# Filter convolution on fp16 high and low parts, and weight maxima turned through TensorE

## The chip, the core and the metric

The kernel runs on one core of one Trainium2 chip. The metric is the device time of one execution in microseconds (us). One core has five engines that run their own instruction queues and wait for one another through semaphores: TensorE (PE, with its weight loads listed apart as PEld), VectorE (DVE), ScalarE (ACT), GpSimd (POOL) and SyncE (SP), which here only issues transfers.

## The reference

The reference is a small language-model tower for 64 sequences of 200 tokens with 64 features: embedding and layer norm, two layers of a frequency-domain filter with a feed-forward network, then an attention block and a mixture of eight experts. What matters here is the filter:

```python
x = item_emb[input_ids] + pos_emb[None, :, :]
x = _ln(x, ln0_w, ln0_b)
for l in range(L):                                   # L = 2
    f = jnp.fft.rfft(x, axis=1, norm='ortho')
    w = (cw[l, :, :, 0] + 1j * cw[l, :, :, 1])[None]
    y = jnp.fft.irfft(f * w, n=seq_len, axis=1, norm='ortho')
    x = _ln(y + x, fln_w[l], fln_b[l])
    h = jax.nn.gelu(jnp.einsum('bsh,hf->bsf', x, d1_w[l]) + d1_b[l], approximate=False)
    h = jnp.einsum('bsf,fh->bsh', h, d2_w[l]) + d2_b[l]
    x = _ln(h + x, iln_w[l], iln_b[l])
...
h = h + _L0_attn_ref(_layernorm(h, axis=-1), L0_attn_Wq, L0_attn_Wk, L0_attn_Wv, L0_attn_Wo)
h = h + _L0_ffn_ref(_layernorm(h, axis=-1), L0_ffn_Wr, L0_ffn_br, L0_ffn_ln_g, L0_ffn_ln_b, L0_ffn_W1, L0_ffn_b1, L0_ffn_W2, L0_ffn_b2)
```

Multiplying the spectrum by `w` is a circular convolution over the 200 positions, with a filter of its own for each of the 64 features.

## The kernel before

A sequence of 200 positions is cut into two halves of 100 (`S`), and the 128 halves (`TILES`) of the 64 sequences lie side by side: `X[s, tile, h]` holds position `s` on the partitions, then tile, then the 64 features, in fp32. The program is a row of blocks, each with its own instruction list per engine and a barrier between them.

**Preparation (line 188 on).** POOL gathers the embeddings with 100 indirect transfers, one for each token column `t` (L278). Into this row a step on the maxima is set: at `t == MAX_AT` (48) POOL waits for four partial maxima and reduces them over the partitions with `partition_all_reduce` (L283). DVE takes the tokens in eight steps (`STEPS`: five of 16 tokens, two of 8, one of 4), each through `centre` (add the positions, sum, subtract the mean) and `scale` (reciprocal root by three Newton rounds, then the product, L372, that writes `X`). Between the steps it prepares weights: the convolution kernels `KERN` from PSUM, the maxima `MXP` (L416) and, after `max_all`, the scaled fp16 high and low parts of the weights (L420 to L434). ACT squares what `centre` leaves (L304). At the end tokens 100 to 127, which lie on partitions and not on columns, are turned: SP writes them to DRAM when seven of the eight steps have been scaled (`n_norm`) and reads them back turned; the last four tokens go by four small transfers, two of them from ACT. The filters are stored to DRAM as fp32 and read back as overlapping windows `T[s, c, 0:200]`, four features at a time, with four buffers (`load_filter`, L141).

**Convolution (line 454 on), once a layer.** For each feature `h` PE runs two fp32 matmuls into the same PSUM columns: a filter block of 100 x 100 as weights, and as moving operand `X[0:S, :, h]`, 128 columns; the second with the halves of each sequence swapped. The profile lists each fp32 matmul as two MATMUL records. After four features DVE adds the bias and writes `Z` (L476).

**Feed-forward (line 486 on).** In layer 0 all 16 groups of 8 tiles go through a software pipeline: `pipelined(eng, count, unroll, stages)` takes a list of (stage, lag) for each engine, and at step s the engine runs, in the order of the list, each stage on group s - lag. In layer 0 the lists are:

```python
pipelined(dve, count, 2, [(scale_in, 1), (centre_in, 0), (residual, 3), (squares_in, 0),
                          (squares_out, 4), (centre_out, 3)])
pipelined(act, count, 2, [(square 0, 0), (affine, 1), (gelu, 1), (square 1, 3)])
pipelined(pool, count, 2, [(rstd 0, 0), (rstd 1, 4), (scale_out, 4)])
pipelined(pe, count, 2, [(transpose_in, 1), (down, 2), (transpose_out, 3), (up, 1)])
```

(the anonymous functions are written out by name here). "0" is the norm at the entry, which needs `centre_in`, ACT's square, `squares_in` (L523), POOL's `rstd 0` (L602 and L604) and `scale_in` (L529); "1" is the norm at the exit, which ends with POOL's `scale_out` (L609), the write of `X`. In layer 1 only two groups go through this block; the other 14 run within the attention block.

**Attention (line 749 on) and experts (line 1206 on)** follow and take the rest of the time.

## Time and profile before

| quantity | value |
| --- | --- |
| three runs | 1556.40, 1556.65 and 1556.91 us; median 1556.65 |
| profiled execution, first to last instruction | 1554.3 us |
| preparation, until the first convolution matmul | 181.2 us |
| convolution of layer 0 | 181.2 to 238.7 us |
| feed-forward of layer 0 | 238.7 to 354.1 us |
| convolution of layer 1 | 354.1 to 411.6 us |
| two groups of feed-forward of layer 1 | 411.6 to 442 us |
| attention with the rest of that feed-forward, then the experts | 442 to 1554.3 us |

The profiled execution spans 1554.3 us, 2.35 us less than the median of the runs; that difference is taken to stay. The engines' busy shares over the whole span say little, since each block has a limit of its own. The times of the blocks are read from the first and last instruction of their lines in the timeline.

### The profile page before, as it was taken

To read this page: it belongs to the slowest core of one execution; us is meant where nothing else is said; L and a number is where in the kernel's file an instruction comes from. 1 tells how busy PE (TensorE), PEld (TensorE's weight loads), DVE (VectorE), ACT (ScalarE), POOL (GpSimd) and SP (SyncE) were. 2 spreads that over 40 slices of the span, in tenths; PEclk is the share of its full clock that TensorE was granted. 3 is DMA by queue.
4 is the path that set the end of the run, shared out by engine and by line. 5 is a ranking of instruction groups with operands and counts; after the bars stand their busy time and mean duration, and the time that the engine had idled before them with its cause. 6 is when DMAs were issued, how large, how long until landed. Compare 5 with 4: busy or idle time off the path is not lost. (4 is left out here: it accounts for less than half of the span.)

```text
span 1554.3 us, 26977 instructions
## 1 busy us (share of the span) xinstructions
PE 1301.0 (84%) x9184; PEld 777.7 (50%) x9184; DVE 951.4 (61%) x1807; ACT 888.0 (57%) x1530; POOL 566.0 (36%) x613
## 2 busy tenths in 40 slices
PE   0220395988759999999999999999899999999997
PEld 0120383447526666666666666666444444444443
DVE  1265324972356666666666666665677777777774
ACT  1010003760137777777777777776677777777775
POOL 5647201980011122222222222211454564555553
PEclk9999997998869999999999999999899999999999
DMA  3611221002000000000000000000000000000000
GB/s 58 126 31 23 68 77 33 1 0 75 25 0 1 1 1 0 0 0 0 0 0 0 0 0 0 0 1 1 1 11 7 6 11 5 5 11 5 11 5 11
DMA packets 55686, 23.84 MB, mean 15 GB/s; under 512 B 37945, under 2 KB 53727, under 8 KB 55583
## 3 DMA queue, kind: packets, MB, share of 16 engines
q1 hardware_dynamic: 52355, 19.92, 5.7%
q0 software_dynamic: 3200, 3.28, 1.0%
q8 instruction: 29, 0.48, 0.1%
q14 instruction: 18, 0.15, 0.0%
q10 hardware_dynamic: 84, 0.01, 0.0%
HBM read 19.06 MB, written 4.12 MB: 15 GB/s over the span
## 5 line engine op out<-in xcount | busy, mean ns | idle before, releaser
L1411 ACT ACTIVATE m_G<-m_PH,B1S,SC 128x400 f32<-128x400 f32 x512 | 309.3, 689 | 69.9 <-PE m_PH L1454 69.9
L1015 ACT ACTIVATE a_AT<-a_PS,SC 100x800 f32<-100x800 f32 x256 | 237.4, 927 | 82.7 <-PE a_PS L1123 80.1
L1137 PE MATMUL a_PO<-a_AT,a_U 100*64 100x200 f32 x2048 | 228.7, 344 | 0.2 <-ACT a_AT L1015 0.2
L843 DVE TENSOR_TENSOR a_TS<-a_PTT,a_TS 64x400 f16<-64x400 f32 x256 | 146.4, 572 | 102.5 <-ACT a_TS L994 97.7
L1122 PE MATMUL a_PS<-a_TS,a_H 128*100 128x200 f16 x1024 | 200.8, 254 | 0.0
L1123 PE MATMUL a_PS<-a_TS,a_L 128*100 128x200 f16 x1024 | 196.3, 250 | 0.0
L1469 PE MATMUL m_PY<-m_G,W2S 128*64 128x400 f32 x1024 | 194.6, 502 | 0.0
L1373 POOL TENSOR_TENSOR m_ACC<-m_ACC,m_YW 128x400 f32<-128x400 f32 x112 | 115.6, 1032 | 157.3 <-DVE m_YW L1312 157.3
L1453 PE MATMUL m_PH<-m_H,W1S 128*128 128x400 f16 x512 | 172.5, 337 | 0.0
L1454 PE MATMUL m_PH<-m_L,W1S 128*128 128x400 f16 x512 | 171.7, 335 | 0.0
L1137 PEld LDWEIGHTS a_PO<-a_AT,a_U 100*64 100x64 f32 x2048 | 126.6, 136 | 84.3 <-issue 49.5
L994 ACT CAST a_TS<-a_PTT 64x400 f16<-64x400 f32 x256 | 124.1, 485 | 70.8 <-PE a_PTT L1081 67.7
L942 POOL TENSOR_TENSOR a_RS<-a_SS,EPS_L 100x4 f32<-100x4 f32 x32 | 6.5, 202 | 428.2 <-DVE a_SS L819 428.2
L466 PE MATMUL YP<-X,T 100*100 100x128 f32 x256 | 78.7, 396 | 98.4 <-PEq L146 92.1
L1122 PEld LDWEIGHTS a_PS<-a_TS,a_H 128*100 128x100 f16 x1024 | 128.0, 125 | 44.5 <-issue 28.2
L835 DVE COPY a_U<-a_PU 100x512 f32<-100x512 f32 x128 | 88.4, 691 | 74.3 <-PE a_PU L1073 72.8
L1123 PEld LDWEIGHTS a_PS<-a_TS,a_L 128*100 128x100 f16 x1024 | 128.3, 125 | 8.6 <-issue 2.9
L1312 DVE SCALAR_TENSOR_TENSOR m_YW<-m_PY,B2S,m_WBS 128x400 f32<-128x400 f32 x128 | 81.1, 634 | 65.3 <-PE m_PY L1469 50.1
L278 POOL DMA_INDIRECT X<-in_L_tok_item_emb_dram,IDX x100 | 104.1, 1041 | 39.8 <-issue 30.1
L578 ACT ACTIVATE f_SQ<-f_CEN 100x512 f32<-100x512 f32 x36 | 21.2, 622 | 157.5 <-DVE f_CEN L517 157.5
L466 PEld LDWEIGHTS YP<-X,T 100*100 100x100 f32 x256 | 48.2, 191 | 106.9 <-issue 98.9
L1469 PEld LDWEIGHTS m_PY<-m_G,W2S 128*64 128x64 f32 x1024 | 72.2, 137 | 54.2 <-issue 50.5
(211 smaller groups left out, 2269.8 us busy)
## 6 DMA issues: line engine op xcount, KB each, us to landing
T<-kernels_dram SPq DMA_DIRECT2D x32, 312.5 KB
out_dram<-m_OUT SPq DMA_DIRECT2D x16, 200.0 KB
X<-in_L_tok_item_emb_dram,IDX POOLq DMA_INDIRECT x100, 2.5
W1N<-in_L_ffn_W_dram SPq DMA_DIRECT2D x2, 512.0 KB
POS<-in_L_tok_pos_emb_dram SPq DMA_DIRECT2D x2, 350.0 KB
turn_dram<-X SPq DMA_DIRECT2D x1, 672.0 KB
X<-turn_dram SPq DMA_DIRECT2D x1, 672.0 KB
W1R<-in_L_ffn_W_dram SPq DMA_DIRECT2D x1, 512.0 KB
```

What stands on the lines that cost most here:

```text
L466: nc.tensor.matmul(yp, T[b][:, c, 0:S], xh, start=True, stop=False)
L843: nc.vector.tensor_tensor(ts[other, h % 2, :], PTT[own, 0:NC], ts[own, h % 2, :], ALU.subtract).then_inc(sem("a_tlow"), 1)
L994: nc.scalar.copy(TS[h // 2 % 2][own, h % 2, :], PTT[own, 0:NC]).then_inc(sem("a_tcast"), 1)
L1015: nc.scalar.activation(AT[k][:], PS[k][0:S, :, 0:NC], ACT.Tanh, scale=SC[0:S, 0:1]).then_inc(sem("a_tanh"), 1)
L1122: nc.tensor.matmul(o, H2[b][:, cols], q, start=True, stop=False)
L1123: last = nc.tensor.matmul(o, L2[b][:, cols], q, start=False, stop=True)
L1137: last = nc.tensor.matmul(PO[bb * HID:(bb + 1) * HID, 0:SEQ], U[b][:, 2 * bb + jc, h, :], AT[h % 2][:, bb, jc * SEQ:(jc + 1) * SEQ], start ...
L1373: nc.gpsimd.tensor_tensor(ACC[b][:], ACC[b][:], YW[e % 2][:], ALU.add).then_inc(sem("m_acc"), 1)
L1411: nc.scalar.activation(G[e % 2][:, k, c, :], PH[i][:, 0:NC], ACT.Gelu, bias=B1S[:, e, c:c + 1], scale=SC[:, 2:3]).then_inc(sem("m_gelu"), 1)
L1453: nc.tensor.matmul(PH[i][:, 0:NC], w, EH2[b][:, k, :], start=True, stop=False)
L1454: nc.tensor.matmul(PH[i][:, 0:NC], w, EL2[b][:, k, :], start=False, stop=True).then_inc(sem("m_h"), 1)
L1469: last = nc.tensor.matmul(PY[k * HID:(k + 1) * HID, 0:NC], W2S[:, e, c, :], G[e % 2][:, k, c, :], start=(c == 0), stop=(c == 1))
```

## The change

The convolution now reads its input and its filter as pairs of fp16 numbers, high part and low part, that share the 4 bytes of one fp32 number. All four products are formed: for each feature, two positions of the halves, two parts of the filter and two of the input make eight fp16 matmuls in place of two fp32 ones. The filters are divided by their largest value first, and the product is multiplied by it again where DVE writes `Z`. The input pairs lie in a new tile `XP`; its high part is a copy by ACT, its low part a subtraction by DVE, for each of the eight token steps and for each of the 16 groups of layer 0's feed-forward. The maxima go through a transposition on PE, a reduction on DVE and a matmul with a diagonal matrix that spreads them over the partitions again, and POOL's row of gathers has no other instruction in it. The filters' own maxima are two more of them, so that the filters are stored only after `max_all`. `U` and `fG` of the attention block lie in `XP` now.

```diff
@@ preparation @@
             def turn_tokens(eng, half):
-                eng.wait_ge(sem("n_norm"), NSTEPS)
+                eng.wait_ge(sem("n_low"), NSTEPS)
...
-                sp.wait_ge(sem("n_norm"), NSTEPS - 1)
-                sp.dma_start(turn_dram[:, most, :], X[S:TILES, most, :]).then_inc(sem("put"), 16)
+                sp.wait_ge(sem("n_low"), NSTEPS - 1)
+                sp.dma_start(turn_dram[:, most, :], XP[S:TILES, most, :]).then_inc(sem("put"), 16)
...
-                    if t == MAX_AT:
-                        pool.wait_ge(sem("maxima"), 4)
-                        nc.gpsimd.partition_all_reduce(MX[:], MXP[:], P, RMAX).then_inc(sem("max_all"), 1)
...
+                def token_high(g):
+                    t, n = STEPS[g]
+                    act.wait_ge(sem("n_norm"), g + 1)
+                    nc.scalar.copy(XP16[:, t:t + n, 0, :], CEN[g % 2][:, 0:n]).then_inc(sem("n_high"), 1)
...
+                    if g > 0:
+                        token_high(g - 1)
+                token_high(NSTEPS - 1)
                 turn_tokens(act, 1)
...
+                pe.wait_ge(sem("maxima"), NMAX)
+                nc.tensor.transpose(MXT, MXP[:], EYE[:]).then_inc(sem("max_turned"), 1)
+                pe.wait_ge(sem("max_diag"), 1)
+                nc.tensor.matmul(MXB, ONES[:], MDIAG[:], start=True, stop=True).then_inc(sem("max_all"), 1)
...
-                    v.tensor_tensor(X[:, t:t + n, :], CEN[b][:, 0:n], rs.unsqueeze(2).broadcast_to([P, n, HID]),
+                    v.tensor_tensor(CEN[b][:, 0:n], CEN[b][:, 0:n], rs.unsqueeze(2).broadcast_to([P, n, HID]),
                                     ALU.mult).then_inc(sem("n_norm"), 1)
+                def low(g, b):
+                    t, n = STEPS[g]
+                    dve.wait_ge(sem("n_high"), g + 1)
+                    nc.vector.tensor_tensor(XP16[:, t:t + n, 1, :], CEN[b][:, 0:n], XP16[:, t:t + n, 0, :],
+                                            ALU.subtract).then_inc(sem("n_low"), 1)
...
+                    if g > 1:
+                        low(g - 2, g % 2)
                     centre(g, g % 2)
...
+                for l in range(LAYERS):
+                    link(nc.vector.tensor_scalar(KERN[:, l, :], KERN[:, l, :], INV[0:HID, 4 + l:5 + l], None, ALU.mult))
+                    link(nc.vector.tensor_copy(KP16[:, l, :, 0], KERN[:, l, :]))
+                    nc.vector.tensor_tensor(KP16[:, l, :, 1], KERN[:, l, :], KP16[:, l, :, 0],
+                                            ALU.subtract).then_inc(sem("kernel_ready"), 1)
...
+                low(NSTEPS - 2, NSTEPS % 2)
+                low(NSTEPS - 1, (NSTEPS - 1) % 2)
@@ convolution @@
-                            xh = X[0:S, :, h]
-
-                            swap = xh.rearrange("s (b u) -> s b u", u=2)[:, :, ::-1]
+                            filt = T[b][:, c, :].bitcast(F16).rearrange("s (n k) -> s n k", k=2)
                             yp = YP[b][:, c, :]
-                            nc.tensor.matmul(yp, T[b][:, c, 0:S], xh, start=True, stop=False)
-                            last = nc.tensor.matmul(yp, T[b][:, c, S:], swap, start=False, stop=True)
+                            for swap in range(2):
+                                for k in range(2):
+                                    w = filt[:, swap * S:(swap + 1) * S, k]
+                                    for j in range(2):
+                                        xh = XP16[0:S, :, j, h]
+                                        if swap:
+                                            xh = xh.rearrange("s (b u) -> s b u", u=2)[:, :, ::-1]
+                                        last = nc.tensor.matmul(yp, w, xh, start=(swap + k + j == 0), stop=(swap + k + j == 3))
@@ feed-forward, layer 0 @@
+                    def low_out(g, b):
+                        dve.wait_ge(sem("f_high"), g + 1)
+                        nc.vector.tensor_tensor(XP16[0:S, ds(g * GT, GT), 1, :], XO[b][:], XP16[0:S, ds(g * GT, GT), 0, :],
+                                                ALU.subtract).then_inc(sem("f_low"), 1)
...
-                                                  (squares_out, 4), (centre_out, 3)])
+                                                  (squares_out, 4), (centre_out, 3), (low_out, 5)])
...
+                    def high_out(g, b):
+                        act.wait_ge(sem("f_norm1"), gb + g + 1)
+                        nc.scalar.copy(XP16[0:S, ds(g * GT, GT), 0, :], XO[b][:]).then_inc(sem("f_high"), 1)
...
-                                               (gelu, 1), (lambda g, b: square(1, g, b), 2 if last_layer else 3)])
+                                               (gelu, 1), (lambda g, b: square(1, g, b), 2 if last_layer else 3)]
+                              + ([] if last_layer else [(high_out, 4)]))
...
-                        nc.gpsimd.tensor_tensor(X[0:S, ds(g * GT, GT), :], CEN[b][:, 1],
+                        if late(g):
+                            pool.wait_ge(sem("f_low"), g - 1)
+                        nc.gpsimd.tensor_tensor(XO[b][:], CEN[b][:, 1],
```

On PE, at the head of the first convolution, stands for the first four features (in the kernel before, 8 matmuls on tile `T0`):

```order
L466 MATMUL YP0_0<-X,T0 100x128 [waits filter_loaded0]
L467 MATMUL YP0_0<-X,T0 100x128
L466 MATMUL YP0_0<-X,T0 100x128
L467 MATMUL YP0_0<-X,T0 100x128
L466 MATMUL YP0_0<-X,T0 100x128
```

and in the changed kernel, where 32 matmuls stand on each of the four tiles, ahead of them the two that turn and spread the maxima:

```order
L349 MATMUL PB<-EYE,MXP 6x128 [waits maxima]
L351 MATMUL PB<-MDIAG,ONES 128x6 [waits max_diag]
L148 UNCONDITIONAL_BRANCH
L495 UNCONDITIONAL_BRANCH [waits barrier_Pool_Activation_PE_DVE_SP_release]
L512 MATMUL YP0_0<-XP,T0 100x128 [waits filter_loaded0]
L512 MATMUL YP0_0<-XP,T0 100x128 x31
```

So the number of matmuls grows from 8 to 32 for four features, on 128 columns each as before.

On ACT, in the loop of layer 0's feed-forward, before, from the last gelu of one step to the first of the next:

```order
L593 ACTIVATE f_G0_1<-f_PH0_3,D1B 128x400 [waits f_h]
L578 ACTIVATE f_SQ0_1<-f_CEN0_1 100x512 [waits f_cen1]
L577 REGISTER_ALU
L578 ACTIVATE f_SQ0_1<-f_CEN0_1 100x512 [waits f_cen0]
L584 ACTIVATE f_XT0_0<-f_PT0,FB,FW 128x400 [waits f_r,f_xt]
```

and in the changed kernel, where `XO` is what POOL's `scale_out` writes:

```order
L644 ACTIVATE f_G0_1<-f_PH0_3,D1B 128x400 [waits f_h]
L629 ACTIVATE f_SQ0_1<-f_CEN0_1 100x512 [waits f_cen1]
L647 REGISTER_ALU
L648 ISA [waits f_norm1]
L648 COPY XP<-f_XO0_0 100x8x64
L628 REGISTER_ALU
L629 ACTIVATE f_SQ0_1<-f_CEN0_1 100x512 [waits f_cen0]
L635 ACTIVATE f_XT0_0<-f_PT0,FB,FW 128x400 [waits f_r,f_xt]
```

The copy of group s - 4, which waits for POOL, now stands between the two squares, ahead of the entry square and the affine step of the next pipeline step.

On DVE, in the preparation, from the last maximum to the weights, before:

```order
L416 TENSOR_REDUCE MXP<-WRN 128x1
L345 TENSOR_TENSOR X<-X,POS 128x1024 [waits pos_filled,gathered5,gathered4]
L347 TENSOR_REDUCE n_SUM<-X 128x16 [waits pos_added]
...
L372 TENSOR_TENSOR X<-n_CEN,n_RS 128x1024 [waits n_newton]
L420 TENSOR_SCALAR MX<-MX 128x4 [waits max_all]
```

and in the changed kernel:

```order
L447 TENSOR_REDUCE MXP<-WRN 128x1
L449 TENSOR_REDUCE MROW<-PB 6x1 [waits max_turned]
L450 TENSOR_SCALAR MDIAG<-EYE,MROW 6x6 [waits prepared]
L400 TENSOR_TENSOR XP<-n_CEN,XP 128x16x64 [waits n_high]
L367 TENSOR_TENSOR X<-X,POS 128x1024 [waits pos_filled,gathered5,gathered4]
...
L394 TENSOR_TENSOR n_CEN<-n_CEN,n_RS 128x1024 [waits n_newton]
L454 TENSOR_SCALAR MX<-PB 128x6 [waits max_all]
```

Two small operations stand ahead of the token step, and each token step from the third on begins with the low part of the step two before it.

## Rows read from the trace of the kernel before

**Rows 1.** The page: the span.
```profile
span 1554.3 us, 26977 instructions
```

**Rows 2.** Windows (stretch, its length, busy us of each engine, PE clock, DMA share, GB/s).
```profile
181.20:238.70 57.50, 56.15 (x256) 47.57 (x256) 16.30 (x16) 0.00 (x0) 0.00 (x0) 0.99 0.22 68
```

**Rows 3.** Timeline, PE, second convolution (start us, us, engine, line, operation, shapes, count).
```profile
354.65 0.61 PE L467 MATMUL YP<-X,T 100*100 100x128 f32 x2
355.08 0.62 PE L466 MATMUL YP<-X,T 100*100 100x128 f32 x2
...
385.21 0.61 PE L467 MATMUL YP<-X,T 100*100 100x128 f32 x2
385.65 0.62 PE L466 MATMUL YP<-X,T 100*100 100x128 f32 x2
```

**Rows 4.** Windows within that convolution, around the rise of the granted clock.
```profile
355.00:358.00 3.00, 3.00 (x16) 3.00 (x15) 0.08 (x1) 0.00 (x0) 0.00 (x0) 0.50 0.02 5
362.00:365.00 3.00, 3.00 (x16) 2.50 (x15) 0.53 (x2) 0.00 (x0) 0.00 (x0) 1.00 0.35 107
```

**Rows 5.** Timeline, PE: contiguous moving operands, in fp32 and in fp16.
```profile
338.99 2.85 PE L633 MATMUL f_PH<-f_XT,D1Z 128*128 128x400 f32 x8
...
1511.38 0.19 PE L1436 MATMUL m_PT<-WRS,m_H 128*100 128x8 f16 x1
...
1512.03 0.33 PE L1453 MATMUL m_PH<-m_H,W1S 128*128 128x400 f16 x1
1512.20 0.33 PE L1454 MATMUL m_PH<-m_L,W1S 128*128 128x400 f16 x1
```

**Rows 6.** Groups by line, DVE, preparation (count, busy us, mean ns, idle before).
```profile
L433 DVE TENSOR_REDUCE BSUM<-BN 128x64 f32<-128x512 f32 x1 | 1.0, 1012 | 0.0
...
L416 DVE TENSOR_REDUCE MXP<-AN 128x1 f32<-128x512 f32 x1 | 0.7, 682 | 0.0
```

**Rows 7.** Timeline, POOL, preparation: the reduction among the gathers.
```profile
92.90 1.24 POOL L283 PARTITION_ALL_REDUCE MX<-MXP  x1 [21.49 <-DVE MXP L416]
94.34 1.19 POOL L278 DMA_INDIRECT X<-in_L_tok_item_emb_dram,IDX  x1 [0.19 <-issue]
```

**Rows 8.** Timeline, end of the preparation: token steps on DVE, turn, first matmul.
```profile
92.69 1.21 DVE L345 TENSOR_TENSOR X<-X,POS 128x1024 f32<-128x1024 f32 x1
...
118.57 1.29 DVE L345 TENSOR_TENSOR X<-X,POS 128x1024 f32<-128x1024 f32 x1 [6.49 <-DMA X<-in_L_tok_item_emb_dram,IDX]
...
140.28 1.23 DVE L345 TENSOR_TENSOR X<-X,POS 128x1024 f32<-128x1024 f32 x1 [8.54 <-DMA X<-in_L_tok_item_emb_dram,IDX]
...
152.19 0.69 DVE L345 TENSOR_TENSOR X<-X,POS 128x512 f32<-128x512 f32 x1 [2.25 <-DMA X<-in_L_tok_item_emb_dram,IDX]
...
162.86 0.69 DVE L345 TENSOR_TENSOR X<-X,POS 128x512 f32<-128x512 f32 x1 [4.19 <-DMA X<-in_L_tok_item_emb_dram,IDX]
...
169.42 0.32 SPq L263 DMA_DIRECT2D turn_dram<-X  x1
...
174.13 2.16 ACTq L194 DMA_DIRECT2D X<-X  x2
...
181.25 0.72 PE L466 MATMUL YP<-X,T 100*100 100x128 f32 x2 [92.14 <-PEq L146]
```

**Rows 9.** Timeline, one step of layer 0's feed-forward on ACT, POOL and DVE.
```profile
298.05 1.14 ACT L578 ACTIVATE f_SQ<-f_CEN 100x512 f32<-100x512 f32 x2
...
298.82 1.04 POOL L609 TENSOR_TENSOR X<-f_CEN,f_RS 100x512 f32 x1 [0.20 <-POOL f_RS L604]
299.98 0.20 POOL L602 TENSOR_TENSOR f_RS<-f_SS,EPS_T 100x8 f32<-100x8 f32 x1
...
301.86 0.20 POOL L602 TENSOR_TENSOR f_RS<-f_SS,EPS_T 100x8 f32<-100x8 f32 x1
...
304.40 1.04 POOL L609 TENSOR_TENSOR X<-f_CEN,f_RS 100x512 f32 x1 [0.20 <-POOL f_RS L604]
...
299.22 1.28 DVE L523 TENSOR_REDUCE f_SS<-f_SQ 100x8 f32<-100x512 f32 x2 [0.23 <-ACT f_SQ L578]
```

More of the change, by code:

```diff
@@ L11 @@
 AX_X = mybir.AxisListType.X
-RMAX = bass.bass_isa.ReduceOp.max
 BATCH = 64
@@ L30 @@
 AHEAD = 2
+NMAX = 4 + LAYERS
 NBIN = SEQ // 2 + 1
@@ L156, in build @@
             KERN = sb(st, "KERN", [HID, LAYERS, LAGS])
+            KPAIR = X[0:HID, S + 16:TILES, :].rearrange("h t d -> h (t d)")[:, 0:LAYERS * LAGS].rearrange("h (l n) -> h l n", l=LAYERS)
+            KP16 = KPAIR.bitcast(F16).rearrange("h l (n k) -> h l n k", k=2)
+            ONES = sb(st, "ONES", [NMAX, P])
+            MROW = sb(st, "MROW", [NMAX, 1])
+            MDIAG = sb(st, "MDIAG", [NMAX, NMAX])
             WX = sb(st, "WX", [HID, 3, HEADS * HID])
@@ L172, in build @@
             BP_ = pb(st, "BP_", [P, HEADS, HID])
-            B1P = pb(st, "B1P", [P, EXPERTS, 2])
+            PB = pb(st, "PB", [P, 512])
+            B1P = PB[:, 0:2 * EXPERTS].rearrange("p (e c) -> p e c", c=2)
+            MXT = PB[0:NMAX, 128:128 + P]
+            MXB = PB[:, 256:256 + NMAX]
             LOADS = {}
@@ L183, in build @@
             NEWTON = 3 + 3 * ROOTS
-            SUM, CEN, SQ = ([sb(st, f"n_{n}{i}", shape) for i in range(2)] for n, shape in
-                            (("SUM", [P, NT]), ("CEN", [P, NT, HID]), ("SQ", [P, NT, HID])))
+            SUM, CEN = ([sb(st, f"n_{n}{i}", shape) for i in range(2)] for n, shape in
+                        (("SUM", [P, NT]), ("CEN", [P, NT, HID])))
+            SQ = [X[:, S:S + NT, :], sb(st, "n_SQ1", [P, NT, HID])[:]]
             SS, RS, RT = (sb(st, f"n_{n}", [P, NT]) for n in ("SS", "RS", "RT"))
@@ L416, in _ @@
                     nc.vector.reduce_max(MXP[:, i:i + 1], w, AX_X, apply_absolute_value=True).then_inc(sem("maxima"), 1)
-                for g in range(2, MAX_AT // NT):
+                dve.wait_ge(sem("max_turned"), 1)
+                link(nc.vector.reduce_max(MROW[:], MXT, AX_X))
+                nc.vector.tensor_scalar(MDIAG[:], EYE[0:NMAX, 0:NMAX], MROW[:], None, ALU.mult).then_inc(sem("max_diag"), 1)
+                for g in range(2, MAX_AT):
                     tokens(g)
                 dve.wait_ge(sem("max_all"), 1)
-                link(nc.vector.tensor_scalar(MX[:], MX[:], 1e-30, None, ALU.max))
+                link(nc.vector.tensor_scalar(MX[:], MXB, 1e-30, None, ALU.max))
                 nc.vector.tensor_copy(SC[:, 2:4], MX[:, 2:4])
@@ L434, in _ @@
                 nc.vector.tensor_scalar(BSUM[:], BSUM[:], 0.5, None, ALU.mult)
-                for g in range(MAX_AT // NT, NSTEPS):
+                for g in range(MAX_AT, NSTEPS):
                     tokens(g)
+                low(NSTEPS - 2, NSTEPS % 2)
+                low(NSTEPS - 1, (NSTEPS - 1) % 2)
         Z = sb(zs, "Z", [P, TILES, HID])
@@ L495, in build @@
                 HB = two("f_HB", [S, GT, HID])
+                XO = two("f_XO", [S, GT, HID])
                 PT = pb(st, f"f_PT{l}", [P, 512])
@@ L754, in build @@
             H2, L2 = two("a_H2", [P, NC], F16), two("a_L2", [P, NC], F16)
-            U = two("a_U", [S, PT_, HEADS, HID])
+            U = [XP[0:S, i * PT_ * HEADS:(i + 1) * PT_ * HEADS, :].rearrange("s (t h) d -> s t h d", h=HEADS) for i in range(2)]
             TS = two("a_TS", [P, 2, NC], F16)
```

31 lines of the change are left out of this document (18 added, 13 removed).

## The prediction, as it was made

> **What bounds the kernel now.** I read the windows of each block first, then the timeline of PE in the convolutions, of POOL and DVE in the preparation, and of ACT, POOL and DVE in the feed-forward of layer 0. The change touches these three; attention and experts, some 1110 of the 1554.3 us [rows 1], keep their instructions.
>
> In the convolution PE is the bound: it is busy 56.15 of 57.5 us and DVE only 16.30 [rows 2]. One fp32 matmul, which is two records, begins every 0.437 us, and 128 of them take 55.9 us. The reader should look at that pace under both clocks: at 354.65 and 355.08 the granted clock is 0.50 (1.2 GHz), at 385.21 and 385.65 it is full (2.4 GHz, as at 362 to 365), and the pace is 0.43 to 0.44 both times [rows 3, 4]. A stream that was held by the array or its weight loads would have become faster. Where the moving operand is contiguous, eight fp32 records of 400 columns take 2.85 us, 0.356 each and 0.89 ns a column [rows 5]; here it is 0.437 / 2 / 128 = 1.71 ns. What differs is that `X[0:S, :, h]` steps over 64 numbers, 256 bytes, from one column to the next. VectorE shows the same price in another place: the sum over 512 numbers takes 1012 ns where they are read 256 bytes apart, and 682 ns where they are neighbours [rows 6]. Neighbouring numbers cost VectorE 1.23 us for 1024 and 0.69 for 512 [rows 8], so 1.05 ns each and 0.15 us of start-up; a distant one costs (1012 - 150) / 512 = 1.68 ns. Two engines of different clocks agree on about 1.7 ns for each fp32 number fetched with a long stride. So the convolution is bound by fetches.
>
> In the preparation POOL's gathers are the bound from 92.9 on: POOL sat 21.49 us before the reduction over the partitions [rows 7], and DVE then waits for gathers four times, 6.49 + 8.54 + 2.25 + 4.19 = 21.5 us [rows 8].
>
> **Convolution.** It is 512 fp16 matmuls a layer in place of 128 fp32 ones (256 records). Each is on 128 columns that lie 256 bytes apart, as before, since high and low part sit where the fp32 number sat. The trace has no fp16 operand with a long stride, so I bound the price. From below: with contiguous operands an fp16 matmul of 400 columns begins every 0.17 us, 0.42 ns a column, 54 ns for 128; and with 8 columns fourteen matmuls on 100-column weights begin in 0.65 us, 46 ns each, so the weights fit behind it [rows 5]. 512 x 0.054 = 28 us a layer. From above: a fetch costs 1.71 ns whatever its width, 218 ns a matmul, 512 x 0.218 = 111.8 us. Between: the fp32 record reads every column twice, once for each half of its number, at 0.85 ns, and fp16 reads it once: 109 ns, 55.9 us, no change. I take the upper end. The record of fp32 has one operand of 128 numbers, and the VectorE sum, which certainly reads each number once, pays the same 1.7 ns. The change then doubles the count of fetched columns: +55.9 us a layer, **+111.8 us**. The weights, 4 bytes apart, are 4 to a stretch of 16 bytes; 100 of them have 218 ns to load. DVE's write of `Z` (16 in a layer, 16.30 us in all [rows 2]) and the filter loads (DMA share 0.22) hide more easily than before.
>
> The Trainium skill, "SBUF — State Buffer", section "Door 1: The DMA port swizzle", says that SBUF has 16-byte lines and that an access pays when it goes to a new line. By that rule fp16 numbers 256 bytes apart pay for each, as fp32 numbers do, and this speaks for one price per fetch and against the lower bound.
>
> **Preparation.** Without the wait POOL issues its last 51 gathers 21.5 + 1.4 us earlier; a gather takes about 1.25 us of POOL, so even with several us lost to collisions they stay ahead of DVE, which becomes the bound. From 92.69 to the transfer at 169.42 are 76.7 us, of which 21.5 idle: 55.3 us of work. Into this chain come: the turn of the maxima, two handoffs to PE and two small operations, 1.1 us; six operations of 64 x 300 on the filters, each under the 0.68 us of the 512-wide sum, 2.7 us; the low parts `low(0)` to `low(4)` at the 1.23 us of L345 on 1024 numbers, 6.2 us, and `low(5)` and `low(6)` at 0.7 us each [rows 6, 8]. The transfer now waits for `low(6)`, and that stands behind the last token step, which ran to 174.1, where ACT's transfers start: +4.8 us. Sum: 55.3 + 1.1 + 2.7 + 6.2 + 1.4 + 4.8 = 71.5, so the transfer starts at 164.2 and not at 169.4, and the first matmul, 11.8 us behind it [rows 8], at 176.0: **-5.2 us**. The high parts on ACT (1.1 us each) are done while DVE does the next root. The filters are stored some 35 us later than before, at about 107 us, still 65 us ahead of their use. Bounds: 0 if collisions with the gathers take it, -9 if the additions are hidden.
>
> **Feed-forward of layer 0.** One step of the pipeline takes 304.40 - 298.82 = 5.58 us [rows 9]. Added are `low_out` on DVE (0.7 us) and `high_out` on ACT (0.6 us). What they cost is decided by a wait: in step s ACT waits for POOL's `scale_out(s-4)` before `high_out(s-4)`, and behind this waiting copy are queued `square(0, s+1)` and `affine(s)`. But POOL's next step begins with `rstd(0, s+1)`, which needs that square. So POOL's step can't start until ACT has come back: handoff 0.04, copy 0.57, square 0.62, handoff 0.03, from DVE's `squares_in` to POOL's start 299.98 - 299.22 = 0.76, first root 301.86 - 299.98 = 1.88, second root 304.40 - 301.86 = 2.54, `scale_out` 1.04 [rows 9]: 7.48 us. Before, this ring was open, for the entry square, the second of the two from 298.05 on, came at about 298.6, ahead of `scale_out` at 298.82. The second root is 0.66 longer than the first, and DVE's two-operand product `f_XN` runs beside it; `low_out` is a second of that kind, for which I add 0.4: 7.9 us. The ring holds from step 4 to 14, 11 steps: 11 x (7.9 - 5.58) = 25.5 us. The last groups pay 4 us more: `affine(15)` behind a copy (1.8), two `low_out` ahead of the last residual (1.2), and copy and `low_out` behind the last `scale_out` (1.3). Together **+29.5 us**. Bounds: 11 x 0.6 + 1.3 = 8 if only DVE's work counts, 11 x (8.3 - 5.58) + 5 = 35.
>
> **Sum.** 1554.3 + 111.8 - 5.2 + 29.5 = 1690.4 us for the profiled execution, and with the 2.35 us by which the median lies above it, 1693 us.
>
> **Rivals.** (1) *One fetch of 0.85 ns per half number.* For it speaks that 0.85 ns is one fetch per cycle of 1.2 GHz; against it VectorE, which would have to fetch twice too. Convolution unchanged: 1693 - 111.8 = 1581. (2) *The faster side: fp32 was what was slow.* If the long stride costs an fp16 operand nothing, as it cost nothing that the rows of contiguous fp16 would show, eight matmuls of 54 ns take 0.43 us where two fp32 take 0.87, 28 us a layer less: 1693 - 111.8 - 56 = 1525. If loads and columns add up, 46 + 54 = 100 ns, it is 51 us a layer, 5 less than before, and 1571. It decides the sign from about 86 ns a matmul down, for then the two convolutions give back the 24 us of the other parts. Against it stands the pace that the clock didn't move [rows 3, 4]. (3) *The ring doesn't close.* Then layer 0's feed-forward costs 8 us and the time is 1671; against it stands the order of ACT's list.
>
> The Trainium skill, "TensorE: Matmul & The Clock Gate", section "Back-to-back issue gap", gives about 81 ns for each pair of weight load and matmul of 128 columns in a stream. By that 512 of them take 41.5 us a layer, an estimate, and the time would be 1552: rival (2) at a middle price.
>
> **Chances.** Forecast with one price per fetch, 0.66 (rival (3) is 0.08 of these); rival (1) 0.16; rival (2) 0.12; a price between those of (1) and the forecast 0.06. The forecast's own range is 1671 to 1704; that alone holds 0.64, and to reach 8 in 10 the range must take in rival (1) and the bounds of its other terms: 1572 to 1704. A measurement of this kernel can tell 0.2%, 3.1 us, from no change: faster 0.09 (three quarters of rival (2)), same 0.01, slower 0.90.
>
> **What the profile would show.** Convolution: records of L512 with starts 0.218 us apart at full clock (0.109 in rival (1), 0.054 to 0.1 in rival (2)), and DVE's writes of `Z` 7.0 us apart. Preparation: POOL's gathers without a gap, DVE without waits for gathers after 93 us, the turning transfer at 164 us. Feed-forward: `scale_out` every 7.9 us, ACT idle on POOL before each copy to `XP`, DVE idle before `squares_in`. I am wrong at the largest term if the distance of records isn't near 0.218, and at the second if ACT never waits for POOL.

## The result, and the profile after

| quantity | before | after |
| --- | --- | --- |
| median of the runs | 1556.53 us (1554.53 to 1556.91) | 1683.47 us (1682.17 to 1684.45) |
| ratio | | 1.0815, 95% interval 1.08 to 1.083 |
| profiled execution | 1554.3 us [rows 1] | 1680.7 us |

The profiled executions differ by 126.4 us. Put side by side by the starts of the blocks, that is:

| stretch | before | after | difference | predicted |
| --- | --- | --- | --- | --- |
| start to the first convolution matmul | 181.25 | 174.78 | -6.5 | -5.2 |
| convolution of layer 0, to DVE's first sum behind it | 57.52 | 113.35 | +55.8 | +55.9 |
| feed-forward of layer 0, to the next convolution matmul | 115.35 | 135.91 | +20.6 | +29.5 |
| convolution of layer 1 | 57.52 | 113.35 | +55.8 | +55.9 |
| all that follows | 1142.6 | 1143.3 | +0.7 | 0 |

The page of the changed kernel answers to rows 1 with its span, and lists the convolution's matmuls among the costliest groups (columns: count, busy us, mean ns of one, idle before):

```profile
span 1680.7 us, 28090 instructions
...
L512 PE MATMUL YP<-XP,T 100*100 100x128 f16 x1024 | 223.8, 395 | 87.3 <-PEq L148 79.7
```

The windows of the two convolutions in the changed kernel (columns as in rows 2) are the answer to rows 2 to 4:

```profile
174.70:286.60 111.90, 111.82 (x512) 92.16 (x512) 16.40 (x15) 0.00 (x0) 0.00 (x0) 1.00 0.12 35
424.00:536.00 112.00, 111.92 (x512) 92.15 (x512) 16.41 (x16) 0.00 (x0) 0.00 (x0) 0.50 0.11 35
```

512 matmuls take 111.8 us and 111.9 us, 0.218 us each. The 1.00 of the first window is not a reading of the clock: this trace has no clock entry before 299.4 us, and a stretch without one is printed as 1.00. The run `open_ring`, described below, has the same instructions up to that point, and its trace has the entries. Its first convolution:

```profile
173.00:285.00 112.00, 111.82 (x512) 92.17 (x512) 16.40 (x15) 0.00 (x0) 0.00 (x0) 0.50 0.11 35
```

So the first convolution most likely ran at 0.50 (1.2 GHz) as the second did, and these two windows do not compare the two levels of the clock. That the array isn't the bound here is shown by the run of strides below: fp16 matmuls on 128 neighbouring columns take 107 ns each at 0.50, half of 218.

The end of the preparation, on the timeline of the changed kernel (start us, us, engine, line, operation, count, idle before and its releaser), answers to rows 7 and 8:

```profile
73.01 3.59 POOL L289 DMA_INDIRECT X<-in_L_tok_item_emb_dram,IDX  x1 [0.30 <-issue]
...
92.11 0.94 POOL L289 DMA_INDIRECT X<-in_L_tok_item_emb_dram,IDX  x1 [0.30 <-issue]
...
162.51 1.02 DVE L400 TENSOR_TENSOR XP<-n_CEN,XP 128x512 f16<-128x512 f32 x2
...
163.29 0.32 SPq L274 DMA_DIRECT2D turn_dram<-XP  x1
163.56 3.68 ACTq L205 DMA_DIRECT2D XP<-XP  x2
...
174.78 0.41 PE L512 MATMUL YP<-XP,T 100*100 100x128 f16 x1 [79.65 <-PEq L148]
```

The gathers run on between 71 and 93 us, where POOL had sat for 21.49 us, the turning transfer starts at 163.3, and the last two low parts on DVE stand right ahead of it.

One step of layer 0's feed-forward in the changed kernel, the answer to rows 9:

```profile
341.28 1.04 POOL L667 TENSOR_TENSOR f_XO<-f_CEN,f_RS 100x512 f32<-100x512 f32 x1 [0.16 <-POOL f_RS L660]
...
342.45 0.62 ACT L648 CAST XP<-f_XO 100x512 f32 x1 [0.17 <-POOL f_XO L667]
...
342.98 0.62 ACT L629 ACTIVATE f_SQ<-f_CEN 100x512 f32<-100x512 f32 x1
...
343.63 1.28 DVE L569 TENSOR_REDUCE f_SS<-f_SQ 100x8 f32<-100x512 f32 x2 [2.14 <-ACT f_SQ L629]
...
344.40 0.20 POOL L658 TENSOR_TENSOR f_RS<-f_SS,EPS_T 100x8 f32<-100x8 f32 x1 [2.08 <-DVE f_SS L569]
...
346.28 0.62 POOL L658 TENSOR_TENSOR f_RS<-f_SS,EPS_T 100x8 f32<-100x8 f32 x1
...
349.10 1.04 POOL L667 TENSOR_TENSOR f_XO<-f_CEN,f_RS 100x512 f32<-100x512 f32 x1 [0.16 <-POOL f_RS L660]
```

The reader can go round the ring: POOL's product, ACT's copy that waited for it, the entry square behind the copy, DVE's sum that waited 2.14 us for the square, and POOL, which waited 2.08 us for the sum. One turn is 349.10 - 341.28 = 7.82 us; from the first to the twelfth `scale_out` (318.09 to 403.83) it is 7.79 in the mean.

One thing was not in the prediction. In the kernel before and in the changed one, POOL's first operation of this feed-forward:

```profile
249.27 0.19 POOL L602 TENSOR_TENSOR f_RS<-f_SS,EPS_T 100x8 f32<-100x8 f32 x1 [82.21 <-issue]
```

```profile
291.01 0.20 POOL L658 TENSOR_TENSOR f_RS<-f_SS,EPS_T 100x8 f32<-100x8 f32 x1 [142.31 <-DVE f_SS L569]
```

DVE's first sum of the block is at 238.77 and at 288.13. So POOL started 10.50 us into the block before, and 2.88 us after. The first row names "issue" as what ended the idle time, the second DVE's sum: before, POOL was late for a reason of its own.

### The profile page after: what moved, and what is told of

It is laid out like the page before. It is cut to its first block and busy times, and to the rows that moved or that the text cites. A ratio compares the mean times of both kernels' runs of the same rounds, so it can differ in the third digit from the quotient of the medians.

```text
span 1680.7 us, 28090 instructions
## 1 busy us (share of the span) xinstructions
PE 1423.6 (85%) x9699; PEld 869.6 (52%) x9699; DVE 973.1 (58%) x1843; ACT 905.1 (54%) x1554; POOL 573.6 (34%) x612
## 5 line engine op out<-in xcount | busy, mean ns | idle before, releaser
L512 PE MATMUL YP<-XP,T 100*100 100x128 f16 x1024 | 223.8, 395 | 87.3 <-PEq L148 79.7
L512 PEld LDWEIGHTS YP<-XP,T 100*100 100x100 f16 x1024 | 184.3, 180 | 126.5 <-issue 87.7
L1195 PE MATMUL a_PO<-a_AT,XP 100*64 100x200 f32 x2048 | 228.7, 344 | 0.0
L1195 PEld LDWEIGHTS a_PO<-a_AT,XP 100*64 100x64 f32 x2048 | 126.5, 136 | 84.0 <-issue 49.2
L521 DVE SCALAR_TENSOR_TENSOR Z<-YP,MX,CBIAS 100x512 f32<-100x512 f32 x32 | 35.0, 1092 | 202.7 <-PE YP L512 202.7
L1180 PEld LDWEIGHTS a_PS<-a_TS,a_H 128*100 128x100 f16 x1024 | 128.2, 125 | 44.5 <-issue 28.2
L893 DVE COPY XP<-a_PU 100x512 f32<-100x512 f32 x128 | 88.4, 691 | 74.2 <-PE a_PU L1131 72.7
L289 POOL DMA_INDIRECT X<-in_L_tok_item_emb_dram,IDX x100 | 108.3, 1083 | 40.0 <-issue 30.2
L658 POOL TENSOR_TENSOR f_RS<-f_SS,EPS_T 100x8 f32<-100x8 f32 x36 | 12.1, 337 | 320.6 <-DVE f_SS L569 320.6
```

The source lines that it names most:

```text
L512: last = nc.tensor.matmul(yp, w, xh, start=(swap + k + j == 0), stop=(swap + k + j == 3))
L1180: nc.tensor.matmul(o, H2[b][:, cols], q, start=True, stop=False)
L1195: last = nc.tensor.matmul(PO[bb * HID:(bb + 1) * HID, 0:SEQ], U[b][:, 2 * bb + jc, h, :], AT[h % 2][:, bb, jc * SEQ:(jc + 1) * SEQ], start ...
```

## Experiments

**The ring opened.** On ACT the copy moves to lag 5 and ahead of the step's other work but the entry square (names written out as in the section on the kernel):

```diff
-pipelined(act, count, 2, [(square 0, 0), (affine, 1), (gelu, 1), (square 1, 3), (high_out, 4)])
+pipelined(act, count, 2, [(square 0, 0), (high_out, 5), (affine, 1), (gelu, 1), (square 1, 3)])
```

> The changed kernel with one edit: on ACT, `high_out` of layer 0's feed-forward runs with lag 5 and directly behind the entry square, no longer with lag 4 at the end of the list; by then POOL's `scale_out` of that group is a whole step old, so ACT does not wait for it ahead of the next entry square. Theory of the ring (ACT waits for POOL, and POOL's next step waits for the square queued behind): one step falls from 7.8 us to about 6.2 (5.56 of the kernel before plus the 0.6 to 0.7 us of `low_out` on DVE), 11 steps, 1683.5 - 18 = 1665.5 us. Rival, that it is the added work and the two-operand operations of DVE and POOL side by side: one step stays at 7.8 us and the time within 2 us of 1683.5.

Measured: 1664.99 us, ratio to before 1.0695 (1.0677 to 1.0713). Its timeline, one step:

```profile
329.26 1.04 POOL L667 TENSOR_TENSOR f_XO<-f_CEN,f_RS 100x512 f32<-100x512 f32 x1 [0.16 <-POOL f_RS L660]
329.75 1.28 DVE L569 TENSOR_REDUCE f_SS<-f_SQ 100x8 f32<-100x512 f32 x2 [0.27 <-ACT f_SQ L629]
...
330.51 0.20 POOL L658 TENSOR_TENSOR f_RS<-f_SS,EPS_T 100x8 f32<-100x8 f32 x1 [0.20 <-DVE f_SS L569]
...
335.21 1.04 POOL L667 TENSOR_TENSOR f_XO<-f_CEN,f_RS 100x512 f32<-100x512 f32 x1 [0.16 <-POOL f_RS L660]
```

DVE now has its square during `scale_out`, and POOL waits 0.20 us for DVE where it waited 2.08. It is the order that does this: the copy still waits for POOL, 7.8 us in nine waits over the block, so the expectation that it would find a product a whole step old did not come true. But the entry square no longer stands behind that wait. Eleven steps take 385.82 - 316.77 = 69.05 us, 6.28 each, and the feed-forward of layer 0 is 16.5 us shorter. The rest of the 18.5 us is 1.6 us of earlier first matmul and the scatter between executions. That shows the ring: the same work in another order is worth 11 x 1.5 us.

**The maxima alone.** The kernel before, whose convolution and feed-forward stay as they were, with only this part of the change:

```diff
-                    if t == MAX_AT:
-                        pool.wait_ge(sem("maxima"), 4)
-                        nc.gpsimd.partition_all_reduce(MX[:], MXP[:], P, RMAX).then_inc(sem("max_all"), 1)
...
+                nc.tensor.transpose(MXT, MXP[:], EYE[:]).then_inc(sem("max_turned"), 1)
+                pe.wait_ge(sem("max_diag"), 1)
+                nc.tensor.matmul(MXB, ONES[:], MDIAG[:], start=True, stop=True).then_inc(sem("max_all"), 1)
```

> The kernel before with the maxima alone taken over TensorE (transpose, maximum of the rows, diagonal, product with ones) and the gathers of POOL without the step between them; the convolution stays fp32 on `X`, with one output copy. Theory: the gathers run through and stay ahead of DVE, DVE loses its four waits on gathers (21.5 us) and pays 1.1 us for the turn of the maxima; the last gather is issued about 18 us earlier, the first convolution matmul starts near 163 and not at 181.25, and the time is 1556.5 - 18 = 1538 us. Rival, that gathers and DVE's operations slow one another when they run side by side: half of it comes back, 1547 us. Rival, that DVE's own chain is the bound all along: under 2 us of gain.

Measured: 1528.66 us, ratio 0.9816 (0.9799 to 0.9832), 28 us less and not 18. Its timeline:

```profile
159.78 0.50 PE L477 MATMUL YP<-X,T 100*100 100x128 f32 x1 [67.00 <-PEq L146]
...
220.19 0.20 POOL L613 TENSOR_TENSOR f_RS<-f_SS,EPS_T 100x8 f32<-100x8 f32 x1 [74.87 <-DVE f_SS L534]
```

The first convolution matmul comes 21.5 us earlier than at 181.25 (expected: 18). The feed-forward starts at 217.31, so POOL is there after 2.88 us again, where it took 10.50: 7.6 us more. Both parts are of the size that the profile after showed, and here nothing but the way of the maxima was changed. (The two parts add to 29 us; what follows the second convolution took 2.5 us longer in this profiled execution.)

**Filter loads out of the way.** In the block of layer 0's feed-forward SP issues four filter loads at once. One wait more in the kernel before:

```diff
+                        sp.wait_ge(sem("f_rs0"), gb + 1)
                         for g in range(NBUF):
                             load_filter(sp, l + 1, g)
```

> The kernel before with one wait more: SP issues the four filter loads of layer 1 (312.5 KB each) only when POOL has made the first root of layer 0's feed-forward. In the trace of before POOL starts its first operation there 10.5 us after the block begins with no wait shown, in the changed kernel 2.9 us after. Theory: POOL waits for its own instructions, which come by a DMA queue (q14) behind the four loads, and in the changed kernel it happened to have them already; with the loads out of the way POOL starts about 3 us after the block, and the time is 1556.5 - 7.5 = 1549 us. Rival, that the instructions take that long whatever else is on the queues, or that POOL is slow to start for another reason: no change, 1556.5 us.

Measured: 1553.62 us, ratio 0.9975 (0.9963 to 0.9986).

```profile
246.49 0.19 POOL L603 TENSOR_TENSOR f_RS<-f_SS,EPS_T 100x8 f32<-100x8 f32 x1 [79.55 <-issue]
```

POOL starts 7.7 us after the block, for 10.5. The theory was right for 2.8 of the 7.6 us only: the loads lengthen the delay, they don't make it. Nor is it the packet of queue q14 that the expectation had POOL wait for: this trace has none on that queue from 238 to 250 us, and one from 250 to 256 us, when POOL had started. The delay needed another cause.

**The price of a stride, by itself.** The changed kernel with other matmuls in the two convolution blocks, a pattern for each of the 16 groups. It leaves out the convolution itself, so its output is not that of the kernel. From its edit (the patterns of the fp16 layer):

```diff
+                                pats = [(ws, F2[:, 0:128 * k:k]) for k in (1, 2, 4, 8, 16, 32, 64, 128)]
+                                pats += [(wc, F2[:, 0:128 * k:k]) for k in (1, 8, 128)]
+                                pats += [(wc, runs(F2, n, 128)) for n in (2, 4, 8, 16)]
...
+                            for i in range(times):
+                                last = nc.tensor.matmul(yp, w, xh, start=(i == 0), stop=(i == times - 1))
```

> A measurement of the disputed price. It is the changed kernel with other matmuls in place of the convolution's, so the filters are not applied and the output is not that of the reference. In layer 0 each of the 16 groups has 32 fp16 matmuls of 128 columns with one pattern of the moving operand: steps of 2, 4, 8, 16, 32, 64, 128 and 256 bytes with the filter as weights at 4-byte steps, then 2, 16 and 256 bytes with neighbouring weights, then runs of 2, 4, 8 and 16 neighbouring numbers every 256 bytes, then steps of 24 bytes. In layer 1 each group has 16 fp32 matmuls: steps of 4 to 256 bytes, runs of 2, 4 and 8 every 256 bytes, swapped pairs at 256 bytes, 48 bytes, and then 32-column weights with near and far columns in fp32 and fp16. Theory of the fetch: 218 ns a record at 256 bytes in fp16 and in fp32, with either kind of weights; about 54 ns (fp16) and 114 ns (fp32) for neighbouring numbers; runs of 2 halve the price of the distance if it is paid per jump. Rival, that weights at 4-byte steps or the count of matmuls are what costs 218 ns: neighbouring columns stay near 218 with those weights, and neighbouring weights change it. Rival, that only some distances collide: 24 or 48 bytes differ from 16 and 32 or 64 by more than their place between them.

One execution, whose time of 1627.82 us says nothing here. The distance between the starts of records of 128 columns, median of the 16 or 32 of each group, in ns:

| moving operand | fp16 | fp32 |
| --- | --- | --- |
| neighbours | 107 (clock 0.50) | 213 (clock 0.51) |
| every 4 bytes | 107, then 56 from 179.8 us on | as above |
| every 8 bytes | 116 | 113 |
| every 16 bytes | 227 | 227 |
| every 32 bytes | 233 | 234 |
| every 64 bytes | 217 | 218 |
| every 128 bytes | 219 | 219 |
| every 256 bytes | 219; with neighbouring weights 217 | 218; in swapped pairs 218 |
| runs of 2 neighbours every 256 bytes | 111 | 110 |
| runs of 4 | 57 | 109 |
| runs of 8 | 56 | 109 |

The windows of some of these stretches, first in fp16 (8 and 256 bytes, neighbours, 256 bytes with neighbouring weights, runs of 2), then in fp32 (neighbours, 8, 16 and 256 bytes, runs of 2):

```profile
180.62:184.20 3.58, 3.58 (x34) 3.58 (x33) 1.11 (x1) 0.00 (x0) 0.00 (x0) 1.00 0.29 92
...
213.00:219.80 6.80, 6.80 (x33) 5.58 (x32) 1.07 (x1) 0.00 (x0) 0.00 (x0) 0.50 0.16 49
220.00:223.30 3.30, 3.30 (x33) 3.29 (x32) 1.08 (x1) 0.00 (x0) 0.00 (x0) 0.50 0.32 97
...
230.70:237.40 6.70, 6.70 (x32) 5.56 (x31) 1.08 (x1) 0.00 (x0) 0.00 (x0) 0.50 0.16 48
237.60:241.00 3.40, 3.40 (x32) 3.38 (x31) 1.08 (x1) 0.00 (x0) 0.00 (x0) 0.50 0.32 98
```

```profile
391.90:398.40 6.50, 6.50 (x31) 6.50 (x32) 0.00 (x0) 0.00 (x0) 0.00 (x0) 0.51 0.01 3
398.50:402.00 3.50, 3.50 (x33) 3.50 (x32) 1.12 (x1) 0.00 (x0) 0.00 (x0) 1.00 0.30 91
402.20:409.20 7.00, 7.00 (x33) 5.79 (x32) 1.11 (x1) 0.00 (x0) 0.00 (x0) 0.95 0.14 46
...
430.90:437.70 6.80, 6.80 (x33) 5.69 (x32) 1.08 (x1) 0.00 (x0) 0.00 (x0) 1.00 0.14 47
437.90:441.30 3.40, 3.40 (x32) 3.39 (x31) 1.08 (x1) 0.00 (x0) 0.00 (x0) 1.00 0.31 94
```

(A window counts the records at its edges too, so its count runs up to two high.)

Three things are to be read. First, at 256 bytes the price is the same for fp16 (at clock 0.50) and fp32 (at 1.00), and for either kind of weights. For fp16 by itself, the clock fell in the middle of two groups: in the steps of 16 bytes at 186.6 us, and in a group of 256 bytes with weights of 32 columns at 476.7 us. PE alone, ahead of each fall and behind it (length, busy and count, clock, DMA share, GB/s):

```profile
184.40:186.50 2.10, 2.10 (x11) 1.00 0.32 97
186.70:191.00 4.30, 4.30 (x21) 0.50 0.05 16
475.00:476.60 1.60, 1.60 (x9) 1.00 0.00 0
476.80:478.30 1.50, 1.50 (x9) 0.50 0.00 0
```

The starts lie 227 ns apart on both sides of the first fall and 217 ns on both sides of the second: the clock makes no difference.

Second, the price is not paid per number. 128 numbers in 64 pairs take 111 and 110 ns, 128 single ones 218. These two rows don't show that 64 jumps cost 1.7 ns each like the 128, since neighbours take about as long there: fp16 107 ns at clock 0.50, fp32 109 ns at 1.00 (the run with near columns in fp32, below). What shows it are the fp16 steps of 8 bytes, which hold 64 stretches of 16 bytes: 116 ns, right behind records of 56 ns, so 1.8 ns for each stretch.

Third, where the price comes to light depends on the type. In fp16, whose neighbours take 56 ns, it does between 4 and 8 bytes: 116 ns with two numbers to 16 bytes, 227 with one. In fp32, whose neighbours take 109 ns at the full clock, two numbers to 16 bytes are hidden at 113 ns, and one is not, at 227.

The rival on weights is out; with weights of 32 columns fp32 also takes 218 ns far apart. The rival on collisions is out as the main cause: steps of 24 bytes in fp16 and of 48 in fp32 cost 227 and 226, among the others. A rest stays: 32 bytes cost 16 ns more than 64, which nothing here explains. The first fp16 group and half of the second run at 107 ns, the rest of the second at 56. The trace's first clock entry begins at 179.8 us, just where the pace changes; the stretch ahead of it has none.

The Trainium skill, "SBUF — State Buffer", section "Door 1: The DMA port swizzle", speaks of 16-byte lines and of at least two hits on a line for the full bandwidth. In fp32 the trace agrees: 113 ns at two numbers to 16 bytes, 227 at one. In fp16 it does not: two numbers to 16 bytes take 116 ns where neighbours take 56, so there two hits are not enough.

**Three products.** The changed kernel without low part times low part:

```diff
-                                    for j in range(2):
+                                    for j in range(2 - k):
```

> The changed kernel without the product of low part and low part, so 384 fp16 matmuls a layer and not 512; the columns stay 256 bytes apart. Theory of one price per fetched column, 218 ns a matmul: 384 x 0.218 = 83.7 us a layer for 111.8, 2 x 28 us less, 1683.5 - 56 = 1627.5 us. Rival, that something beside PE (DVE's write of `Z`, the filter loads) sets the pace of a group: under 10 us less.

Measured: 1629.00 us, ratio 1.0466 (1.0448 to 1.0483), 1.5 us from what was expected. Windows of its convolutions:

```profile
174.74:258.40 83.66, 83.66 (x384) 69.06 (x384) 16.32 (x15) 0.00 (x0) 0.00 (x0) 1.00 0.15 46
396.03:479.70 83.67, 83.67 (x384) 69.05 (x384) 16.31 (x15) 0.00 (x0) 0.00 (x0) 0.50 0.15 46
```

The time goes with the number of matmuls, 0.218 us each. (This trace, too, has no clock entry in the first window; its first begins at 271.5 us.)

**Near columns in fp32.** The kernel before, with a copy by ACT, which is idle in this block, to a layout in which a feature's columns are neighbours:

```diff
+                @block.scalar
+                def _(act):
+                    for g in range(CSTEPS):
+                        if g >= NBUF:
+                            act.wait_ge(sem("conv_mm"), cb + g - NBUF + 1)
+                        nc.scalar.copy(XC[g % NBUF][:], X[0:S, :, g * CH:(g + 1) * CH].rearrange("s t c -> s c t")
+                                       ).then_inc(sem("turned_x"), 1)
...
+                        pe.wait_ge(sem("turned_x"), cb + g + 1)
...
-                            xh = X[0:S, :, h]
+                            xh = XC[b][:, c, :]
```

> The kernel before, fp32 as it was, but ACT, idle in the convolution, copies each group of four features from `X` into one of four buffers in which the 128 columns of a feature are neighbours, and the matmuls read that. Theory: the jump of 256 bytes was the price, and PE falls to the pace of neighbours, 110 ns a record at the full clock (213 ns were seen at the low one), 256 x 0.110 = 28.2 us a layer for 55.9, and about 1 us a layer until the first copy is there; ACT has 16 x 1.1 = 18 us of copies, DVE 16 us, the loads 16 x 1.5 = 23 us, all below PE: 1556.5 - 55 + 2 = 1503 us at the full clock. Rival, the clock takes it back: 256 x 0.213 = 54.5 us a layer and 1556 us. Rival, that PE and ACT reading and writing side by side or the loads become the bound: 1.75 us a group can't be held, 2.2 us or more, 1518 us.

Measured: 1509.40 us, ratio 0.9698 (0.9682 to 0.9714). Windows, the first 3.5 us, a later stretch and the whole of the first layer, and the groups of ACT and DVE in it:

```profile
179.20:182.70 3.50, 3.47 (x16) 3.50 (x17) 0.00 (x0) 2.77 (x3) 0.00 (x0) 0.50 0.02 7
186.00:189.00 3.00, 3.00 (x30) 3.00 (x29) 2.00 (x2) 2.08 (x2) 0.00 (x0) 1.00 0.40 115
179.23:210.30 31.07, 31.07 (x256) 30.96 (x256) 15.66 (x15) 15.69 (x15) 0.00 (x0) 0.90 0.42 125
```

```profile
L460 ACT COPY XC<-X 100x512 f32<-100x512 f32 x16 | 16.9, 1073 | 19.6 <-PEq L147 10.1 <-PE YP L477 9.6
L486 DVE TENSOR_TENSOR Z<-YP,CBIAS 100x512 f32<-100x512 f32 x16 | 16.7, 1042 | 23.8 <-PE YP L477 23.8
```

The convolution takes 31.0 us for 55.9. Its records start every 213 ns while the granted clock is 0.50 and every 107 to 110 at 1.00: once the fetch is cheap, PE follows the clock, which it didn't before. The first stretch at the low level accounts for the 2.8 us over the expected 28.2. With the like of it in layer 1 that is most of the 6 us by which the time lies above the expected 1503. ACT pays the jumps now, and has time: 1.07 us a copy, 17 of 31 us.

**Near columns in fp16.** The same for the changed kernel with its four products, two copies a group:

```diff
-                                        xh = XP16[0:S, :, j, h]
+                                        xh = XC[b][:, j, c, :]
```

> The changed kernel with its four fp16 products, but ACT copies high and low part of each group of four features into buffers in which the 128 columns of a feature are neighbours. Theory of the fetch: 512 matmuls at 55 ns (28.2 us a layer) at the full clock for 111.8, 1683.5 - 167 + 4 = 1520 us, and 107 ns or 54.8 us a layer at the low clock, 1573 us; both ends show that fp16 as such wasn't slow. Rival, that ACT's copies (two of 512 numbers a group, 1.1 us each at the price of a jump, 35 us a layer) are then the bound: 35 us a layer, 1533 us. Rival, that count or weights of fp16 matmuls were the price: 1683 us.

Measured: 1526.84 us, ratio 0.9808 (0.9792 to 0.9824). Window of the first layer and ACT's group:

```profile
176.49:207.80 31.31, 31.21 (x512) 30.96 (x512) 16.85 (x15) 29.38 (x30) 0.00 (x0) 1.00 0.42 125
```

```profile
L502 ACT COPY XC<-XP 100x512 f16<-100x512 f16 x31 | 30.6, 1081 | 0.0
```

fp16 as such was not slow: 512 matmuls take 31.2 us, as long as 256 fp32 records with near columns. But four fp16 products give nothing over two fp32 matmuls either, and here ACT, without idle time and 29.4 of 31.3 us busy in the window, stands as close to the bound as PE.

**The reduction put back.** The run with the maxima alone, with a reduction that nobody waits for among the gathers (its input is a spare tile that POOL fills ahead of the first gather):

```diff
+                    if t == 48:
+                        pool.wait_ge(sem("spare"), 1)
+                        nc.gpsimd.partition_all_reduce(SPARE[1][:], SPARE[0][:], P, bass.bass_isa.ReduceOp.max).then_inc(sem("spare"), 1)
```

> The run with the maxima alone over TensorE, and among its gathers, behind the 49th, one reduction over the partitions on POOL again, of a spare tile of ones that nobody reads and with no wait on DVE. In every kernel so far that has this operation POOL starts its first operation in layer 0's feed-forward 8 to 11 us after the block begins, and in every kernel without it after 2.9 us. Theory: the reduction itself makes POOL late there (whatever it leaves behind on POOL has to be replaced before the next plain operation); the gap of 7.5 us comes back, 1528.7 + 7.5 = 1536 us, and 1 to 2 us more if the gathers feel it. Rival, that the gap hung on the wait or on where POOL's instructions lie by chance: POOL starts after 2.9 us, 1528.7 to 1531 us.

Measured: 1541.88 us, 13.2 us above the run with the maxima alone (1528.66; ratio to before 0.9911, 0.9894 to 0.9927). POOL's timeline:

```profile
77.48 0.39 POOL L291 PARTITION_ALL_REDUCE SPARE<-SPARE  x1 [5.99 <-issue]
```

```profile
232.75 0.19 POOL L618 TENSOR_TENSOR f_RS<-f_SS,EPS_T 100x8 f32<-100x8 f32 x1 [82.42 <-issue]
```

The gap is back: POOL starts 232.75 - 222.27 = 10.5 us after the block. And ahead of the reduction, which waits for no one, POOL sits 5.99 us. That was not expected; it moved the first convolution matmul from 159.78 to 164.76. The Trainium skill, "GPSIMD Engine Reference", section "2.1 Instruction dispatch", says that the first call of a freshly loaded POOL kernel pays about 6 us for its load, with no instruction of its own in the profile. The 5.99 us agree with that in size; no row shows what POOL does in them.

**POOL woken earlier.** The kernel before, with a spare fill and a spare root in the convolution block, where POOL is free:

```diff
+                        nc.gpsimd.memset(SPARE[0][:], 1.0).then_inc(sem("spare"), 1)
+                        pool.wait_ge(sem("spare"), 1)
+                        nc.gpsimd.tensor_tensor(SPARE[1][:], SPARE[0][:], SPARE[0][:], ALU.pow)
```

> The kernel before, with a spare fill and a spare root of 4 numbers on POOL during the convolution of layer 0, when POOL has nothing else to do. Theory as for the reduction put back: the first plain operation after the reduction pays, and here it pays under the convolution, so POOL starts its first operation in the feed-forward 2.9 us after the block begins for 10.5, 1556.5 - 7.6 = 1549 us, and the spare fill is late instead. Rival, that the gap belongs to the start of the feed-forward's instructions: it stays at 10.5 us and the time at 1556.5 us.

Measured: 1548.10 us, ratio 0.9953 (0.9936 to 0.9969). POOL's timeline:

```profile
180.69 0.10 POOL L458 MEMSET SPARE<- 128x4 f32 x1 [14.27 <-POOLq L147]
187.56 1.05 POOL L460 TENSOR_TENSOR SPARE<-SPARE 128x4 f32<-128x4 f32 x1 [6.78 <-issue]
241.12 0.20 POOL L610 TENSOR_TENSOR f_RS<-f_SS,EPS_T 100x8 f32<-100x8 f32 x1 [52.51 <-DVE f_SS L531]
```

The delay now lies under the convolution, 6.78 us ahead of the spare root, and the feed-forward's first operation follows DVE at once. The fill was not late; it is the two-operand operation that pays. So where nothing hides it, this reduction over the partitions costs POOL 6 us ahead of itself and some 7 ahead of the next two-operand operation.

**The best of it.** The maxima over TensorE and the near columns on ACT together, in fp32:

> The run with the maxima alone over TensorE (1528.7 us) and the copy to neighbouring columns on ACT together. Both gains add if they are in separate blocks: 1528.7 - 53 = 1476 us at the full clock of TensorE, 1528 if the clock falls to the low level in both convolutions.

Measured: 1481.73 us, ratio 0.9521 (0.9506 to 0.9537): 4.8% faster than the kernel before and 12% faster than the changed one. It is 6 us above what was expected. The convolution of layer 1:

```profile
303.18:334.10 30.92, 30.92 (x256) 30.81 (x256) 15.67 (x15) 15.69 (x15) 0.00 (x0) 0.91 0.42 125
```

## Why the prediction was right or wrong

**Convolution, +111.8 forecast, +111.7 measured.** Right in mechanism and size. The one open price, an fp16 operand with a long stride, was taken as that of fp32 from two rows (the pace that didn't follow the clock, and VectorE's sum at 1.68 ns), and the strides show it: 219 ns in fp16, 218 in fp32. The records were forecast 0.218 us apart at full clock; they were that far apart, but the clock was 0.50 in the second convolution and most likely in the first. Rival (1), half the price for half the number, is out by the same rows, and by the three products: 56 us less in the two convolutions for 128 matmuls less in each. Rival (2) is out for this layout, and would have been right for another: with near columns fp16 runs at 56 ns. The Trainium skill's 81 ns for a pair ("TensorE: Matmul & The Clock Gate", section "Back-to-back issue gap") was met by none of the streams here, at 56, 107 and 218 ns.

**Preparation, -5.2 forecast, -6.5 measured.** The chain was the predicted one: DVE waits for no gather after 93 us, the transfer starts at 163.3 (forecast 164.2), the matmul at 174.8 (176.0). The two halves are now known apart: the maxima give 21.5 us, and the fp16 parts take 15.0 of them back (174.78 - 159.78; forecast, from the terms for filters and low parts, 2.7 + 6.2 + 1.4 + 4.8 = 15.1). The reduction's own start, 5.99 us where it was put back, cost nothing in the kernel before, for it lay under the wait: the last maximum ends at 92.77 us, and the reduction starts at 92.90 [rows 7].

```profile
92.62 0.15 DVE L416 TENSOR_REDUCE MXP<-WRN 128x1 f32<-128x8 f32 x1
```

**Feed-forward, +29.5 forecast, +20.6 measured.** The ring was right, and its step was a little long: 7.79 us for 7.9. The link that I had set too high is the second root with `scale_out`'s turn, 349.10 - 346.28 = 2.82 for 2.94. From the first to the twelfth `scale_out` the changed kernel takes 85.7 us and the kernel before 61.1: 24.6 us for 25.5. The tail took 3.6 for 4 (its three parts, as the prediction lists them, add to 4.3). That is 28.2 of 29.5. The step that failed is one that I didn't make: the block's start was taken as unchanged, and it became 7.6 us shorter. The row with "issue" before POOL's first operation was there; I had not asked why POOL was late. The reduction's removal, costed in the preparation only, acts a second time at 249 us, 156 us behind the reduction [rows 7]. The two runs with and without the reduction and the early root show it; the filter loads beside it make up 2.8 us of the delay at this one place, by the run with late loads. What POOL does in the rest no row shows.

**Sum.** 1690.4 forecast for the profiled execution, 1680.7 measured: 7.6 us of the 9.7 are that start, 1.3 the preparation, 1.3 the ring and its tail, 0.1 to 0.2 the convolutions, and 0.7 the other way in what follows. The median, 1683.47, lies in the forecast's own range of 1671 to 1704. The median lies 2.8 us above the profiled execution, where I had added 2.35. Rival (3), a ring that stays open, did not come about by itself; where another order of ACT's list opens it, the same work costs 18.5 us less.

## What to carry to other kernels

Before splitting a product into more matmuls, ask what a matmul is bound by: if its pace doesn't follow the granted clock and its columns lie 16 bytes or more apart, it pays 1.7 ns a column or slightly more, in fp16 as in fp32, and a copy to neighbouring columns by an idle engine may halve it (56 to 31 us a layer here, in fp32). Where an engine in a software pipeline gets one more step, look at what is queued behind the wait of that step, and whether the engine waited for needs it: putting one copy behind the square was worth 18 us. And the one reduction over the partitions on POOL had a price in two places: ahead of itself, if no wait hides it, and ahead of the next two-operand operation, 156 us later and on the path.
